# The expert stage of a graph network: router batches among the neighbour sums, four banks for weak sums, merged comparisons, turns and last stage by tiles

**Profiler page.** The page is one execution under the profiler, slowest core; times in us unless marked ns, Lnnn a source line. Parts: engine busy times, 40 slices in busy tenths (PEclk is TensorE's granted clock), DMA queues, the critical chain, the costliest instruction groups (busy, mean ns, idle before and its releaser), DMA issues. The chain is left out here.

```text
span 852.3 us, 14544 instructions
## 1 busy us (share of the span) xinstructions
PE 732.7 (86%) x4697; PEld 637.6 (75%) x4698; DVE 592.3 (69%) x1212; ACT 449.4 (53%) x712; POOL 169.4 (20%) x154
## 2 busy tenths in 40 slices
PE   2778788999689998758989986999998999999994
PEld 2455488989588998557968875789977898778883
DVE  7599878887558888747968974675466644575453
ACT  0456467675557676118858863254442545334541
POOL 8000067772348873300000000000000000000000
PEclk9999989999689999668999998899999999989997
DMA  7953115555215655250000000301202021100000
GB/s 140 188 136 135 56 47 143 140 142 137 62 41 146 152 143 131 70 182 40 2 1 1 1 1 1 98 2 50 89 14 96 0 84 63 49 0 18 31 0 15
DMA packets 70774, 60.68 MB, mean 71 GB/s; under 512 B 11160, under 2 KB 65027, under 8 KB 70353
## 3 DMA queue, kind: packets, MB, share of 16 engines
q1 hardware_dynamic: 60631, 41.95, 18.0%
q10 hardware_dynamic: 628, 10.52, 4.6%
q0 software_dynamic: 9472, 7.67, 4.5%
HBM read 37.82 MB, written 22.16 MB: 70 GB/s over the span
## 5 line engine op out<-in xcount | busy, mean ns | idle before, releaser
L850 PE MATMUL psum<-src_hot,parts 125*128 125x312 f32 (+1 forms) x920 | 148.8, 318 | 17.6 <-DVE running L1107 14.9
L850 PEld LDWEIGHTS psum<-src_hot,parts 125*128 125x128 f32 x920 | 138.3, 195 | 22.0 <-DVE running L1107 11.0
L1107 DVE TENSOR_TENSOR_SCAN running<-keep_all,running,psum 128x625 f32<-128x625 f32 (+1 forms) x64 | 96.8, 1512 | 27.8 <-PE psum L860 15.6
L1032 POOL DMA_INDIRECT res<-pooled_rows,src_index x50 | 66.3, 1327 | 124.3 <-issue 103.8
L1098 DVE TENSOR_SCALAR src_hot<-src_all,node_col 125x626 fp32r (+1 forms) x160 | 81.1, 566 | 8.8 <-PE psum L850 8.5
L2021 DVE TENSOR_TENSOR hidden_lo<-hidden_row,hidden_hi 128x640 fp32r<-128x640 f32 x48 | 39.6, 826 | 67.7 <-ACT hidden_row L1935 67.4
L1935 ACT ACTIVATE hidden_hi<-psum,b_strong 128x640 fp32r<-128x640 f32 x48 | 38.2, 795 | 85.8 <-PE psum L1737 85.1
L953 ACT COPY rows<-psum 125x640 f32<-125x640 f32 x66 | 45.0, 681 | 63.2 <-PE psum L860 59.3
L1737 PE MATMUL psum<-w_hi,hidden_hi 128*128 128x256 f32 x240 | 70.6, 294 | 7.7 <-DVE hidden_lo L2021 7.7
L492 PE MATMUL psum<-onehot,dst_hot 125*125 125x500 bf16 x185 | 56.9, 393 | 16.8 <-DVE onehot L572 16.7
L1032 POOL DMA_INDIRECT got<-pooled_rows,src_index x50 | 66.8, 1336 | 20.0 <-issue 13.1
(11 more groups left out here) (291 smaller groups left out, 1582.3 us busy)
## 6 DMA issues: line engine op xcount, KB each, us to landing
max_rows<-rows SPq DMA_DIRECT2D x66, 280.0 KB
w_raw<-in_L_gnn_strong_W SPq DMA_DIRECT2D x24, 512.0 KB, 4.4
keep_all<-keep_row ACTq DMA_DIRECT2D x1, 5156.2 KB
src_all<-src_row ACTq DMA_DIRECT2D x1, 5035.4 KB
w_raw<-in_L_gnn_weak_W SPq DMA_DIRECT2D x6, 512.0 KB, 4.3
max_rows<-rows SPq DMA_DIRECT2D x66, 32.5 KB
b_weak<-in_L_gnn_weak_b SPq DMA_DIRECT2D x1, 1500.0 KB
res<-pooled_rows,src_index POOLq DMA_INDIRECT x50
```

The lines of the kernel that those rows point to most:

```text
L850: last = nc.tensor.matmul(messages(n, hi)[:, lo:hi], parts[:, part, s, :], src_hot[:, h % 2, s, lo:hi], start=k == 0, stop=k == 2 * T - 1)
L1032: pool.indirect_dma_start(out=got[q % 2][:, j, :], out_offset=None, in_=g.pooled_rows[layer], in_offset=bass.IndirectOffsetOnAxis(ap=g.src ...
L1107: nc.vector.tensor_tensor_scan(running[:, n % 2, :], g.keep_all[:, ds(group * N, N)], taken(n), 0.0 if first else running[:, (n + 1) % 2, ...
```

**Starting point.**

| | before |
|---|---|
| median of 3 runs | 859.17 us (856.27 to 862.21) |
| profiled execution | 854.28 us, its span 852.3 us |
| mean granted TensorE clock | 0.943 |
| busy: TensorE, VectorE, ScalarE, GpSimd | 732.7, 592.3, 449.4, 169.4 us |
| experts, from the first turn to the end of the span | 520.64 to 852.3 us |
| four router batches in layers 1, 2, 3 (on the chain of waits) | 5.60, 4.28, 5.16 us |
| granted clock at the end of the batches of layers 1 and 3 (543 to 546, 748 to 750) | 0.51, 0.50 |
| TensorE busy in the 3.50 us from 650.50 (layer 2, ahead of the first weak read) | 1.36 us |

**Task.**

```python
def _L3_gnn_ref(x, edge_index, ...):            # layers L = 3, H = 256, NW = NS = 4, TOPK = 2
    deg = clip(segment_sum(ones, dst), 1.0)[:, None]
    h = x @ W_in + b_in
    for l in range(L):
        agg = jax.ops.segment_sum(h[src], dst, num_segments=N) / deg
        logits = jnp.concatenate([h, agg], axis=-1) @ router_W[l] + router_b[l]
        vals, idx = jax.lax.top_k(logits, TOPK)
        gates = jax.nn.softmax(vals, axis=-1)
        gate_dense = jnp.zeros_like(logits).at[rows, idx].set(gates)
        weak = relu(einsum('nh,ehf->nef', agg, weak_W[l]) + weak_b[l])
        sh = relu(einsum('nh,ehf->nef', agg, strong_W1[l]) + strong_b1[l])
        strong = einsum('nef,efh->neh', sh, strong_W2[l]) + strong_b2[l]
        moe = einsum('ne,neh->nh', gate_dense, concatenate([weak, strong], axis=1))
        conf = sigmoid(h @ conf_W[l] + conf_b[l])
        h = h + conf * moe
    return h @ W_out + b_out

# the whole: four graph stages, each with a residual and a layer norm
x = _layernorm(x + _L0_gnn_ref(x, src, dst, ...))   # max pooling over neighbours
x = _layernorm(x + _L1_gnn_ref(x, edge_index))      # sum over neighbours
x = _layernorm(x + _L2_gnn_ref(x, edge_index, ...)) # three attention layers
x = _layernorm(x + _L3_gnn_ref(x, edge_index, ...)) # the experts: the change is here
```

**Modification.** In each layer the two router batches with the turned `h` now stand between the two halves of the neighbour sums, and each half has a count of its own. ScalarE alone copies both halves of the sums; VectorE makes both rounded halves and both remainders from these copies. The weak sums take four banks in turn, two of which the second hidden row uses later. The comparisons of the five tiles are one instruction each, and the two steps of the confidence stand behind the weak sums. The turn of `h` waits for each tile by itself. The last stage goes by tiles: two transposes, one copy by ScalarE, products into a bank of its own, addition and statistics on VectorE; the epsilon is the bias of the root, the shared `normalise` takes the place of a layer norm of its own, and the store is in two parts. Declarations of semaphores are left out here.

```diff
                 nc.vector.tensor_scalar(y[:, t, :], r[:, t, :], g.ln_mv[:, t, 0:1], g.ln_rstd[:, t:t + 1],
                                         ALU.subtract, ALU.mult).then_inc(g.normalised, 1)
             nc.vector.wait_ge(g.normalised, (T + 1) * (k + 1))
-
-        def layernorm_vector(chain, r, y, k):
-
-            for t in range(T):
-                last = nc.vector.bn_stats(g.ln_stats[:, t, :], r[:, t, :])
-            chain.link(last)
-            for t in range(T):
-                last = nc.vector.bn_aggr(g.ln_mv[:, t, :], g.ln_stats[:, t, :])
-            chain.link(last)
-            nc.vector.tensor_scalar(g.ln_var[:, :], g.ln_mv[:, :, 1], EPS, None, ALU.add).then_inc(g.ln_var_ready, 1)
-            nc.vector.wait_ge(g.ln_std_ready, k)
-            chain.link(nc.vector.reciprocal(g.ln_rstd[:, :], g.ln_std[:, :]))
-            for t in range(T):
-                last = nc.vector.tensor_scalar(y[:, t, :], r[:, t, :], g.ln_mv[:, t, 0:1], g.ln_rstd[:, t:t + 1],
-                                               ALU.subtract, ALU.mult)
-            return last
-
-        def layernorm_scalar(k):
-            nc.scalar.wait_ge(g.ln_var_ready, k)
-            nc.scalar.activation(g.ln_std[:, :], g.ln_var[:, :], ACT.Sqrt).then_inc(g.ln_std_ready, 1)
...
-    WEAK_BANK, STRONG_BANK = 4, 6
+    WEAK_BANKS, BIAS_BANK, STRONG_BANK = (4, 5, 2, 3), 4, 6
+    TURN_BANKS, OUT_BANK = (0, 1, 2), 3
...
+
+        def h_turned(t):
+            return g.bank(TURN_BANKS[t % 3])[:, 0:2 * P]
...
                 strong(LAYERS - 1, 2, (LAYERS - 1) * ITEMS + 2)
                 strong(LAYERS - 1, 3, (LAYERS - 1) * ITEMS + 3)
-                sp.wait_ge(y_ready, 1)
-                sp.dma_start(g.out.rearrange("(t p) f -> p t f", p=P), y[:, :, :]).then_inc(stored, 16)
-                sp.wait_ge(stored, 16)
+                out = g.out.rearrange("(t p) f -> p t f", p=P)
+                for lo, hi in ((0, 3), (3, T)):
+                    sp.wait_ge(g.normalised, 3 * (T + 1) + 1 + hi)
+                    sp.dma_start(out[:, lo:hi, :], y[:, lo:hi, :]).then_inc(stored, 16)
+                sp.wait_ge(stored, 32)
...
                 def turn_h(n):
 
-                    pe.wait_ge(h_ready, n + 1)
-                    for k in range(2):
-                        for t in range(T):
+                    for t in range(T):
+                        pe.wait_ge(h_ready, n * T + (t + 1))
+                        for k in range(2):
                             last = nc.tensor.transpose(g.wide(2 * k)[:, t * P:(t + 1) * P],
                                                        h[:, t, k * FULL:(k + 1) * FULL], g.ident[0:P, 0:P])
                     last.then_inc(turned, 1)
...
                 with pe.Fori(0, LAYERS) as l:
                     turn_h(l)
 
-                    for f in range(2):
+                    def sum_neighbours(f):
                         for lo, hi in ROWS:
                             for s in range(T):
                                 last = nc.tensor.matmul(g.wide(4 + 2 * f)[:, lo:hi], h[:, s, f * FULL:(f + 1) * FULL],
                                                         g.count[:, s, lo:hi], start=s == 0, stop=s == T - 1)
-                    last.then_inc(agg_done, 1)
-
-                    pe.wait_ge(h_t_ready_s, l + 1)
-                    pe.wait_ge(h_t_ready_v, l + 1)
+                        last.then_inc(agg_done, 1)
 
                     def logit_part(k, start, stop):
                         for t in range(T):
...
                                                     start=start and t == 0, stop=stop, skip_group_check=True)
                         return last
 
+                    sum_neighbours(0)
+                    pe.wait_ge(h_t_ready_s, l + 1)
+                    pe.wait_ge(h_t_ready_v, l + 1)
                     logit_part(0, True, False)
                     logit_part(1, False, False)
-                    pe.wait_ge(agg_ready_s, l + 1)
-                    pe.wait_ge(agg_ready_v, l + 1)
+                    sum_neighbours(1)
+                    pe.wait_ge(agg_ready, l * 2 + 1)
                     logit_part(2, False, False)
+                    pe.wait_ge(agg_ready, l * 2 + 2)
                     logit_part(3, False, True).then_inc(logits_done, 1)
 
                     pe.wait_ge(pads_ready, 2)
...
                     for t in range(T):
                         for q in range(WPAIR):
                             n = t * WPAIR + q
-                            if n >= 2:
-                                pe.wait_ge(weak_read, l * (T * WPAIR) + (n - 1))
+                            if n >= len(WEAK_BANKS):
+                                pe.wait_ge(weak_read, l * (T * WPAIR) + (n - len(WEAK_BANKS) + 1))
                             for k in range(2):
                                 at = (k * NW + 2 * q) * HID
-                                last = product(g.bank(WEAK_BANK + n % 2)[:, :], [x[:, k, t * PAD:(t + 1) * PAD] for x in (agg_hi, agg_lo)],
+                                last = product(g.bank(WEAK_BANKS[n % 4])[:, :], [x[:, k, t * PAD:(t + 1) * PAD] for x in (agg_hi, agg_lo)],
                                                [w[:, slot(0), at:at + 2 * HID] for w in (w_hi, w_lo)], k == 0, k == 1)
                             last.then_inc(weak_done, 1)
 
...
                         pe.wait_ge(w_lo_ready, l * ITEMS + (e + 2))
                         for m in range(4):
                             n = e * 4 + m
+                            if n == 1:
+                                pe.wait_ge(weak_read, l * (T * WPAIR) + (T * WPAIR - 2))
                             if n >= 2:
                                 pe.wait_ge(hidden_hi_ready, l * (NS * 4) + (n - 1))
                             for lo in (0, WIDTH // 2):
...
                                 if t >= 2:
                                     pe.wait_ge(bias_read, l * T + (t - 1))
                                     pe.sem_inc(bias_bank_seen, 1)
-                                nc.tensor.matmul(g.bank(WEAK_BANK + t % 2)[0:P, 0:HID], gate_t[:, t * P:(t + 1) * P],
+                                nc.tensor.matmul(g.bank(BIAS_BANK + t % 2)[0:P, 0:HID], gate_t[:, t * P:(t + 1) * P],
                                                  g.b_strong2[:, ds(l, 1), :].rearrange("p l f -> p (l f)"), start=True, stop=True).then_inc(bias_done, 1)
                         def strong_part(t, ks):
                             for k in ks:
...
                                 pe.wait_ge(strong_read, l * (NS * T) + (e * T + t - 1))
                             strong_part(t, ks).then_inc(strong_done, 1)
 
-                turn_h(LAYERS)
-                pe.wait_ge(h_t_ready_s, LAYERS + 1)
-                pe.wait_ge(h_t_ready_v, LAYERS + 1)
-                for t in range(T):
-                    to = g.bank(t)[0:P, 0:D]
-                    for k in range(2):
-                        nc.tensor.matmul(to, g.x_t[:, k, t * P:(t + 1) * P], g.w_out[:, k, :], start=k == 0, stop=False)
-                    last = nc.tensor.matmul(to, g.ones[0:1, 0:P], g.b_out[:, :], start=False, stop=True)
-                last.then_inc(y_done, 1)
+                for t in range(T + 1):
+                    if t < T:
+                        pe.wait_ge(h_ready, LAYERS * T + t + 1)
+                        if t >= 3:
+                            pe.wait_ge(h_t_ready_s, LAYERS + t - 2)
+                        for k in range(2):
+                            last = nc.tensor.transpose(h_turned(t)[:, k * P:(k + 1) * P], h[:, t, k * FULL:(k + 1) * FULL], g.ident[0:P, 0:P])
+                        last.then_inc(turned, 1)
+                        nc.tensor.matmul(g.bank(OUT_BANK + t)[0:P, 0:D], g.ones[0:1, 0:P], g.b_out[:, :], start=True, stop=False)
+                    if t:
+                        pe.wait_ge(h_t_ready_s, LAYERS + t)
+                        for k in range(2):
+                            last = nc.tensor.matmul(g.bank(OUT_BANK + t - 1)[0:P, 0:D], g.x_t[:, k, (t - 1) * P:t * P], g.w_out[:, k, :],
+                                                    start=False, stop=k == 1)
+                        last.then_inc(y_done, 1)
 
             @block.scalar
             def _(act):
...
                     act.wait_ge(strong_done, l * (NS * T))
                     split_high(act, l, 0)
                     split_high(act, l, 1)
-                    act.wait_ge(agg_done, l + 1)
-                    nc.scalar.copy(agg_t[:, 0, :], g.wide(4)).then_inc(agg_ready_s, 1)
-                    nc.scalar.copy(nodes(agg_hi, 0), g.wide(4).rearrange("p (t n) -> p t n", n=P)).then_inc(agg_hi_ready_s, 1)
+                    for k in range(2):
+                        act.wait_ge(agg_done, l * 2 + (k + 1))
+                        nc.scalar.copy(agg_t[:, k, :], g.wide(4 + 2 * k)).then_inc(agg_ready, 1)
                     act.wait_ge(shifted_ready, l + 1)
                     nc.scalar.activation(shifted[:, :, :], shifted[:, :, :], ACT.Exp)
```

(76 more changed lines are left out.)

**Effect.** Change in run time: -0.95%.

The changed kernel takes 850.18 us, the median of 12 runs (847.74 to 854.67), against 858.81 us for the kernel before beside it (median of 12). The ratio is 0.9905 with a 95% interval of 0.9882 to 0.9928: 8 to 9 us faster, about 1%. The profiled execution took 848.51 us, its span is 846.5 us.

A forecast was written before the change was run, and what follows sets the result against it. TensorE was taken to set the pace in the three expert layers, except where it waits for VectorE. Routing 2, clock 1, turns 2 and last stage 6 made 11 us, so 848.0 us, range 842.5 to 853.5.

The forecast's parts named there:

- The routing: From router to hidden rows in each expert layer: net about 0.7 us saved a layer, 2 us in all.
- the turns: Transposes of `h`, made tile-wise so that eight of ten run under the updates: 1.0 us at each of two layer borders.
- the last stage: Last turn to end of normalisation, 12.05 us: in tiles about 6.5 left, gain 5.5, or 6 with the smaller last store.
- The step on the clock: Router batches in layers one and three, split by a wide product, may keep full clock: about 1 us of at most 2.2.
- the four banks: In the weak sums: TensorE no longer stops behind the routing, but its wait moves to the gate copy; little gain survives.
- the limit: VectorE, from first weak read to the copy of the turned gates, needs its 15.9 us all the same.
- the comparisons: In VectorE's routing: fifteen small ones taking 2.24 us become three wide instructions taking about 1.4, so 0.8 us saved.
- the logits: In the routing: VectorE's copy, rounding and remainder in series after the second half of the sums, some 0.3 us later.
- The smaller second store: At the end of the last stage: perhaps 0.5 us gained on the smaller last store.

**Why the prediction was right in direction and in range, and which steps were off.**

The prediction was 848 us, 11 us faster; measured were 850.2 us and a gain of 8.6 by the medians (ratio 0.9905, a gain of 0.95%, where a chance of 0.70 had stood on more than 1%). The routing and the turns held about as said, and the last stage gave two thirds of what was said. The step on the clock came true for the router batches, but not for the whole. And the four banks, which had been given no cost, took about 8 us. That the number came so near is in part luck: the two profiled executions differ by 5.8 us, half of what was forecast, and the medians by more because the profiled execution before lay 4.5 us below its median, the one after 1.7.

**The main cause of the outcome.** The change is several gains less one loss. The gains are a shorter routing on VectorE, router batches without lower clock, turns by tiles, and the last stage by tiles. The loss comes with the four banks: with two banks and all else as changed the kernel took 842.0 us (ratio 0.9817, 0.9785 to 0.9849), so the four banks cost about 8 us; put alone into the kernel before they made it slower, 862.1 us (ratio 1.0067, 1.003 to 1.0105). They let TensorE run ahead of VectorE, which changes next to nothing in when the gates are ready (0.25 us a layer), and so move its waiting to one place ahead of the bias products, the small products with the turned gates between the hidden rows, in pieces of up to 2.3 us. Behind such a piece of over 2 us the granted clock was 0.50 over the hidden rows in 6 of 8 cases seen, and there TensorE is on the path: in the changed kernel's first layer 12 products took 3.50 us instead of 1.95, and from the first bias product to the second expert's strong products it was 28.5 us instead of 23.0 in the first layer before, 5.5 us lost. That the pause is enough, without the banks, was shown with two banks and a gate copy made later by 1.7 us a layer: 857.2 us, where the delay alone would give 847, with slow hidden rows behind two of its three pauses of over 2 us. Taking the wait away by issuing the bias products one hidden row later did not help (851.1 us): a pause of 1.9 us came in its place, with strong products at the lower clock behind it in all three layers. And the banks alone are not enough: with all four router batches behind both halves of the sums and four banks kept, the pauses were at most 1.2 us, no hidden row was slow, and the kernel took 843.8 us.

**The routing and the gate copy: the limit held, a cost was missed.** It was said that VectorE's series up to the copy of the turned gates is the limit, that the bank gain would not survive it, and that about 0.7 us a layer come from the comparisons, net of a later start. From the first weak read to the end of that copy VectorE took 15.86 us before and 15.97 after. From the start of the sums to its end it took 36.32 us in the second layer before and 35.16 in the third after (both at full clock in the batches), 1.2 us less where 0.7 had been said. The comparisons gave 0.8 of it, as said, and the four banks 0.25; the logits came only 0.1 us later (15.12 us after the start of the sums, before 15.04), where 0.3 had been said. What was missed is that a wait which only moves is not neutral: TensorE stood 1.57, 2.14 and 1.14 us ahead of the weak products of the three layers before, with the full clock behind each in the profiled execution; with four banks alone it stood 2.16, 2.25 and 2.29 us ahead of the bias products, and the hidden rows behind two of these were slow.

**The clock: right for the batches, wrong for the whole.** It was said that router batches split by wide products might keep the full clock, worth about 1 us. The batches did: 2.09 us for the first two in all layers, where four had taken 5.60 and 5.16 at the lower clock in layers one and three instead of 4.28, so 2.2 us in sum. But in the changed kernel the slow stretches went elsewhere, and to dearer places. In the second layer one lay on the second half of the neighbour sums, 7.12 us instead of 5.42. In the first layer it left the routing: the weak products then ran at full clock, TensorE was early, and the long pause and the slow hidden rows followed. With the batches back behind both halves the kernel took 843.8 us (ratio 0.9844, 0.9812 to 0.9875), 5 to 6 us faster than the changed one. There the slow stretch falls on batches and weak products, where VectorE's series hides most of it. With two banks the split order had the lower clock for 7 us only in its three layers, in the changed kernel for 24, so the split by itself is not what was dear.

The Trainium skill, "TensorE: Matmul & The Clock Gate", section "What's actually happening", says that there are two clocks, 1.2 and 2.4 GHz, and that "activity releases the throttle". The traces agree with both levels (0.50 and 1.00 granted) and show falls behind pauses, but two pauses of 2.1 and 2.2 us had no fall behind them, and in the second layer of the changed kernel the clock fell at 640.5, in the sums, where TensorE had been busy without a gap since 633.55. The Trainium skill's section "A second HAM failure mode: psum-queue depth-cycling" of that page tells of a kernel in which short idle times between groups of products made the clock change to and fro. Read onto this case, that would make two banks, with their waits for a bank that was read, the worse choice. The measurement says the other way round: with two banks TensorE waited once for a weak bank, 1.65 us in the first layer, nothing was slow behind it, and the kernel was 8 us faster.

**The turns: held.** 1.0 us at each of two layer borders was said. From the last strong product of a layer to the sums of the next it was 2.34 us before and 1.50 after, so 0.84 each time.

**The last stage: mechanism right, size too large.** 6 us were said, on the view that VectorE's 0.85 us a tile sets the pace; it was 4.0 (18.46 us from the last strong product to the end, then 14.48). TensorE set the pace, with 1.26 us a tile: 0.22 for the transposes, 0.41 for a bias row one partition deep, and 0.63 for the product; VectorE took 0.83 a tile, near what was said. The 0.41 and the 0.63 stood in the trace before (L1897 and L1896 of its chain). The smaller second store gave 0.2 us, not 0.5. A run with the old last stage did not settle this share by time (ratio 0.995, 0.9898 to 1.0003), so it rests on the traces: 18.46 and 18.49 us in two with the old stage, 14.46 to 14.55 in five with the new one.

**What stays open.** Single executions of one kernel spread by 9 us before the change and by 7 after it, but by 2 to 3 us in the changed kernel with two banks or with the batches behind both halves. Which stretches are slow in the executions that were not profiled is not known, so the 8 us of the four banks are measured as a whole, and only 6.7 of them seen in the pair of traces: 5.5 us in the first layer and 1.5 in the second, less 0.25 in the third. The 1.5 are nearly all the slow half of the sums (1.7); that half was slow behind each of the four layers with slow hidden rows in the traces of the split order, and behind none of the four with every hidden and strong product at full clock, but why is not shown. Nor is it known why two of eight long pauses had no slow stretch behind them. Two banks together with the old place of the batches was not tried.

**What to carry to other kernels.**

Before giving an engine more buffers, ask where it waits next: if another engine's series sets the time, more buffers only move the waiting and make it longer in one piece, and what stands behind that piece counts. A pause of TensorE of over 2 us ahead of work on the path cost 5.5 us here in the layer where the clock fell behind it. In a last stage by tiles add up each engine's time for one tile, single rows for a bias included, and take the largest.

**What the runs showed of the hardware that was not expected.**

Stretches of TensorE at the lower clock came in every profiled execution, and both their length and their place counted. From the first turn of `h` to the last strong product they made 7 us in the changed kernel with two banks (842.0 us), 14 with its router batches behind both halves (843.8), 24 in the changed kernel itself (850.2) and 38 with two banks and the gate copy made 1.7 us later in each layer (857.2); in the kernel before, without the gains of the change, it was 17 (858.8). The kernel with the batches behind both halves took 5.52 instead of 4.28 us for its forty narrow products in one layer and was still among the fastest, since nothing else on the path was slow. One of the slow stretches, in the sums of the changed kernel's second layer, began after 7 us in which TensorE had been busy without a gap. And a delay of 1.7 us a layer on VectorE, 5.0 us in sum, cost 15 us at the median: in the profiled execution 18.7 us, of which 13.7 were products at the lower clock.
